# Another order of the steps of the last four tiles in a decoder layer, on every engine

### Which function is being tuned?

```python
# x (16,128,512); scan over axis 1, 16 states per feature
def attn(x, W_dbc, b_dbc, W_dt, b_dt, A_log, D):
    A = -jnp.exp(A_log)
    deltaBC = x @ W_dbc.T + b_dbc
    delta_lo, Bmat, Cmat = deltaBC[..., :128], deltaBC[..., 128:144], deltaBC[..., 144:]
    delta = jax.nn.softplus(delta_lo @ W_dt.T + b_dt)
    deltaA = jnp.exp(delta[..., None] * A)
    BX = delta[..., None] * Bmat[:, :, None, :] * x[..., None]
    _, hs = jax.lax.associative_scan(_scan_combine, (deltaA, BX), axis=1)
    return jnp.einsum('blds,bls->bld', hs, Cmat) + D * x

def xattn(h, mem, mask):                 # mem (16,128,512), mask (16,128)
    scores = jnp.einsum('bsd,bmd->bsm', h, mem) / sqrt(512)
    attn = softmax(jnp.where(mask[:, None, :], scores, -1e30), axis=-1)
    return where(any(mask, -1)[:, None, None], jnp.einsum('bsm,bmd->bsd', attn, mem), 0)

def ffn(x, factors, bias):               # factors (8,512,512)
    return jnp.einsum('btd,rde->bte', x, factors) / sqrt(8) + bias

x = layernorm(x + attn(x, ...))          # "1" in the names of the steps
x = layernorm(x + xattn(x, ctx, mask))   # "2"
x = layernorm(x + ffn(x, factors, bias)) # "3"
```

### What does the change do?

New slots for the steps of tiles 12 to 15, most by one slot and some by more; the loop's end is raised so that it holds them. No instruction is added or taken away, and no wait or buffer differs. A step that isn't in a tile's old entry (tile 12 has none) had the slot of `FINISH`. What changes on each queue, with the unit order left as it was:

- tile 12: x1_norm, x1T, z2_shift, x2_norm, x2T, x2T_copy and the four FFN steps one slot earlier (its mean still in slot 235, ahead of the norm); its z3_norm behind tile 14's x1_norm and tile 13's z2_mean.
- VectorE: tile 15's z1_mean ahead of tile 14's max; tile 13's z3_norm ahead of tile 15's z2_stats.
- PE: tile 14's readout ahead of tile 15's scores; tile 15's pT ahead of tile 13's ffn3 (and still ahead of tile 14's x2T); tile 15's ffn0 ahead of tile 14's ffn3.
- ScalarE: tile 15's pT_copy behind tile 14's x2T_copy.

```diff
@@ -79,12 +79,22 @@
               x2T_copy=17, ffn0=18, ffn1=19, ffn2=20, ffn3=21, z3_stats=21, z3_mean=22, rstd2=23, z3_norm=25,
               store_out=23, load_ctxT=9, load_ctx=13)
 LATE = {
-    13: dict(z2_mean=12, rstd1=12, z2_shift=14, x2_norm=15, x2T=18, x2T_copy=18, ffn0=19, max=7, rstd0=0,
-            x1_norm=3, x1T=5, x1T_copy=5, scores=6, probs=7, ffn1=21, ffn2=23, ffn3=23, z3_stats=24, z3_mean=25,
-            store_out=28, rstd2=24, z3_norm=26),
-    14: dict(z3_mean=23, probs=9, x1T=6, store_out=24, rstd1=14, pT_copy=12),
-    15: dict(ffn1=20, ffn2=20, pn=9, readout=13, rstd2=24, rstd0=0, x2T_copy=18, probs=9, rv=9, pT=11, pT_copy=11,
-            z2_stats=11, z2_mean=13, rstd1=12, z2_shift=14, x2_norm=16, x2T=15, ffn0=17, x1_norm=2, ffn3=20, max=7),
+    12: dict(z1_stats=0, z1_mean=2, rstd0=0, x1_norm=2, x1T=4, x1T_copy=5, scores=6, max=6, probs=8, rv=8, pn=9,
+            pT=10, pT_copy=10, readout=11, z2_stats=11, z2_mean=12, rstd1=12, z2_shift=13, x2_norm=15, x2T=15,
+            x2T_copy=16, ffn0=17, ffn1=18, ffn2=19, ffn3=20, z3_stats=21, z3_mean=22, rstd2=23, z3_norm=26,
+            store_out=23),
+    13: dict(z1_stats=0, z1_mean=2, rstd0=0, x1_norm=3, x1T=5, x1T_copy=5, scores=6, max=7, probs=7, rv=8, pn=9,
+            pT=10, pT_copy=10, readout=11, z2_stats=11, z2_mean=12, rstd1=12, z2_shift=14, x2_norm=15, x2T=16,
+            x2T_copy=15, ffn0=19, ffn1=21, ffn2=21, ffn3=23, z3_stats=24, z3_mean=24, rstd2=23, z3_norm=25,
+            store_out=24),
+    14: dict(z1_stats=2, z1_mean=2, rstd0=1, x1_norm=3, x1T=6, x1T_copy=5, scores=6, max=6, probs=9, rv=10, pn=9,
+            pT=10, pT_copy=12, readout=11, z2_stats=11, z2_mean=12, rstd1=13, z2_shift=14, x2_norm=15, x2T=15,
+            x2T_copy=15, ffn0=18, ffn1=19, ffn2=20, ffn3=21, z3_stats=21, z3_mean=23, rstd2=28, z3_norm=24,
+            store_out=19),
+    15: dict(z1_stats=0, z1_mean=1, rstd0=4, x1_norm=2, x1T=5, x1T_copy=5, scores=7, max=7, probs=9, rv=8, pn=9,
+            pT=8, pT_copy=12, readout=13, z2_stats=11, z2_mean=13, rstd1=12, z2_shift=15, x2_norm=16, x2T=15,
+            x2T_copy=18, ffn0=16, ffn1=21, ffn2=22, ffn3=23, z3_stats=21, z3_mean=24, rstd2=24, z3_norm=26,
+            store_out=22),
 }
 FACTORS = (4, 46)
 
@@ -93,7 +103,7 @@
     return UNIT_NO[t + IT - 1, C - 1, t] + LAG
 
 
-END = finish(NT - 1) + 34
+END = finish(NT - 1) + 60
 
 
 def project_slot(step, t):
```

### What does the profiler show before the change?

The page is one execution under the profiler, slowest core; times in us unless marked ns, Lnnn a source line. Parts: engine busy times, 40 slices in busy tenths (PEclk is TensorE's granted clock), DMA queues, the critical chain, the costliest instruction groups (busy, mean ns, idle before and its releaser), DMA issues.

```text
span 478.6 us, 8926 instructions
## 1 busy us (share of the span) xinstructions
PE 442.3 (92%) x3302; PEld 371.4 (78%) x3302; DVE 409.3 (86%) x593; ACT 393.1 (82%) x742; POOL 371.2 (78%) x340
## 2 busy tenths in 40 slices
PE   8788898989999999999999999999999999989695
PEld 7678898978787878888787878888787777777542
DVE  3968897888989898998989898998989999997733
ACT  3979888989898988989898989989898978795321
POOL 3766798888879798887879798887878898988410
PEclk9799999999999999999999999999999999999999
DMA  6492747410323231312323131302322112130201
GB/s 190 142 367 67 242 133 242 141 38 24 131 69 133 68 132 45 114 41 77 125 66 133 67 132 47 121 36 77 122 68 89 66 68 66 46 111 0 90 10 56
DMA packets 20317, 47.79 MB, mean 100 GB/s; under 512 B 2673, under 2 KB 3153, under 8 KB 18610
## 3 DMA queue, kind: packets, MB, share of 16 engines
q1 hardware_dynamic: 19698, 46.64, 28.5%
q10 hardware_dynamic: 576, 0.59, 0.5%
HBM read 42.89 MB, written 4.33 MB: 99 GB/s over the span
## 4 chain that ended last, share of the span: by engine, by line
PE 60%; DVE 26%; ACT 6%; issue 5%; POOL 1%; DMA 1%; SPq 0%; POOLq 0%; DVEq 0%; ACTq 0%
DVE h_sb L889 18%; PE bx_ps L563 14%; PE y_ps L563 13%; PE at_ps L704 9%; PE at_ps L563 4%; PE pj_ps L563 3%; PE pj_ps L596 3%; PE pj_ps L671 3%; PE pj_ps L573 3%; DVE st_sb L823 2%; PE pj_ps L579 2%; ACT a_sb L459 2%; PE at_ps L688 2%; ACT prod_sb L473 2%; DVE prod_sb L813 1%
## 5 line engine op out<-in xcount | busy, mean ns | idle before, releaser
L415 POOL TENSOR_TENSOR h_sb<-h_sb,C_sb 128x512 f32<-128x512 f32 x256 | 321.2, 1276 | 40.8 <-DVE h_sb L889 39.2
L889 DVE TENSOR_TENSOR_SCAN h_sb<-a_sb,bx_ps 128x512 f32<-128x512 f32 x256 | 304.4, 1205 | 15.8 <-PE bx_ps L563 12.3
L459 ACT ACTIVATE a_sb<-delta_sb,A_sb 128x508 f32<-128x508 f32 (+3 forms) x304 | 189.0, 642 | 0.8 <-DVE delta_sb L790 0.5
L473 ACT ACTIVATE prod_sb<-dx_sb,BC_sb 128x512 f32<-128x512 f32 x240 | 170.2, 712 | 1.4 <-PE bx_ps L563 1.4
L563 PE MATMUL bx_ps<-ident_sb,prod_sb 128*128 128x128 f32 x1024 | 158.1, 278 | 13.3 <-DVE h_sb L889 10.5
L563 PEld LDWEIGHTS bx_ps<-ident_sb,prod_sb 128*128 128x128 f32 x1024 | 119.2, 142 | 63.2 <-issue 35.2
L563 PE MATMUL y_ps<-ident_sb,h_sb 128*128 128x128 f32 x1024 | 153.2, 273 | 0.1
L563 PEld LDWEIGHTS y_ps<-ident_sb,h_sb 128*128 128x128 f32 x1024 | 119.8, 141 | 0.8 <-issue 0.5
L388 POOL TENSOR_TENSOR rstd_sb<-ve_sb,mhalf_sb 128x1 f32<-128x1 f32 x48 | 26.3, 548 | 52.6 <-DVE ve_sb L829 51.4
L704 PE MATMUL at_ps<-F_sb,x2T_sb 128*128 128x512 f32 x96 | 49.1, 593 | 0.0
L823 DVE BATCH_NORM_STATS2 st_sb<-at_ps 128x6 f32<-128x512 f32 x24 | 16.7, 696 | 19.8 <-PE at_ps L688 13.9
(11 more groups left out here) (134 smaller groups left out, 428.5 us busy)
## 6 DMA issues: line engine op xcount, KB each, us to landing
C_sb<-c_spread SPq DMA_DIRECT2D x13, 1024.0 KB, 4.8
delta_sb<-in_factors SPq DMA_DIRECT2D x32, 256.0 KB, 4.1
xT_in<-in_xT SPq DMA_DIRECT2D x16, 256.0 KB, 5.2
x_in<-in_x SPq DMA_DIRECT2D x16, 256.0 KB, 5.4
ctxT_in<-in_ctxT SPq DMA_DIRECT2D x14, 256.0 KB, 2.9
ctx_in<-in_ctx SPq DMA_DIRECT2D x14, 256.0 KB, 2.7
out<-o_sb SPq DMA_DIRECT2D x14, 256.0 KB, 2.1
C_sb<-c_spread SPq DMA_DIRECT2D x2, 768.0 KB, 4.2
```

The lines of the kernel that those rows point to most:

```text
L415: nc.gpsimd.tensor_tensor(h, h, C_sb[:, v.i % 2, v.n, :], ALU.mult).then_inc(hc_ready, 1)
L459: nc.scalar.activation(a_sb[:, g % RA, 0:n, r, 1:], delta_sb[:, c, lanes(i)[0]:lanes(i)[-1] + 1, 1:], ACT.Exp, scale=A_sb[:, c, s:s + 1]). ...
L473: nc.scalar.activation(prod_sb[:, n % RP, r, :], dx_sb[:, j % IT, :], ACT.Copy, scale=BC_sb[:, j, s:s + 1]).then_inc(prod_ready, 1)
L889: nc.vector.tensor_tensor_scan(h_sb[:, k % RH, :], flat(a_sb[:, v.group % RA, v.n, :, :]), bx_ps[:, k % 2, :], 0.0, ALU.mult, ALU.add).the ...
```

### What were the times without the change?

| | before |
|---|---|
| median of 3 runs | 481.47 us (480.77 to 481.79) |
| the profiled execution | 480.39 us, its span 478.6 us |
| PE busy | 442.3 us (92%) |
| VectorE (DVE) busy | 409.3 us (86%) |
| ScalarE (ACT) busy | 393.1 us (82%) |
| GpSimd (POOL) busy | 371.2 us (78%) |

### Faster or slower?

Change in run time: -0.35%.

| | before | after |
|---|---|---|
| median (20 runs each) | 481.81 us (480.07 to 483.91) | 480.28 us (478.75 to 481.72) |
| ratio | | 0.9965, 95% interval 0.9954 to 0.9975 |
| span of the profiled execution | 478.6 us | 477.9 us |

A forecast was written before the change was run, and what follows sets the result against it. The prediction took the last 50 us to be bound by tile 15's chain of dependent steps on in-order engines. Terms 0.6 + 0.73 + 0.7 + 0.7 - 0.3 = 2.4 us saved; 481.5 - 2.4 = 479.0 us, range 477.8 to 480.4.

The forecast's parts named there:

- Tile 14's norm ahead of tile 12's output norm: VectorE: tile 14's first norm no longer held by the output norm (447.55 to 448.28); 0.73 us saved.
- Tile 15's mean ahead of tile 14's maximum: VectorE: tile 15's rstd is ready when the maximum ends, so its first norm loses a 0.66 us GpSimd wait; 0.7 us saved.
- Tile 12's FFN one slot earlier: PE: tile 12's second norm, transpose and FFN fill holes of 0.62 and 0.17 us; last scans about 0.6 us earlier.
- Tile 13's output norm out of the way of tile 15's second mean: VectorE: the norm no longer stands between tile 15's second statistics and mean, a 0.71 us hold; 0.7 us saved.
- The probability copy behind tile 14's x2 copy: ScalarE: tile 15's copy of transposed probabilities waits behind a copy of about 0.6 us, partly hidden; 0.3 us lost.
- The way to the slow side: PE idles on unready steps at new positions, delaying tile 15's readout beyond the head start; about 482.6 us, slower 0.05.
- The last FFN: PE: tile 15's 3.60 us FFN loses its wait; one tile 14 step inside fits room left by 1.53 us idle.

### Why the forecast of a gain was right and its sum too large

The forecast was 2.4 us saved (479.0 us, range 477.8 to 480.4; its terms give 2.43 us, and 481.47 - 2.43 is 479.0, where the rounded figures that it prints give 479.1). The kernel took 480.28 us instead of 481.81 us; by the ratio of the runs that is 1.7 us less (1.2 to 2.2); in the traces the tail, from the scan of slot 246 to the start of the last output norm, fell from 47.30 to 45.86 us, by 1.44 us. So the direction held, the time lay just inside the upper edge of the range, and the sum was 0.7 to 1 us too large. That it came so near is in part luck: the cost of a copy's place was put about 0.8 us too low, and an item that was left out, worth 0.84 us, made up for it.

**The main cause** is VectorE's queue at two places. With tile 14's first norm put ahead of tile 12's output norm alone, the tail fell by 0.93 us; with tile 15's first mean put ahead of tile 14's maximum as well, by 1.55 us, as much as with all entries of the new table (1.44 us). All the others together added nothing, though some of them gained and some lost.

**Tile 14's norm ahead of tile 12's output norm** was forecast at 0.73 us, the length of the output norm. It was worth 0.95 us at the norm's start: the output norm, which started 3.66 us behind the last scan, had also waited for its rstd (the reciprocal standard deviation, which GpSimd computes); tile 14's norm in that place starts at 3.44 us, 0.22 us sooner. Before, GpSimd finished that rstd, the second of these two, at 447.51 and the output norm started at 447.55:

```profile
446.45 1.06 POOL L388 TENSOR_TENSOR rstd_sb<-ve_sb,mhalf_sb 128x1 f32<-128x1 f32 x2
```

Everything behind the output norm had waited along. An item in an ordered queue holds the next one by its own wait and its work.

**Tile 15's mean ahead of tile 14's maximum** was forecast at 0.7 us and gave 0.62 us. The hop from a mean to the norm by way of GpSimd leaves VectorE idle for 0.66 us each time; placed before the maximum, it runs while PE does the scores. The reason why it reaches the end is one that the forecast hadn't named: tile 14's row factor (on VectorE, from the sum of its exponentials) stands behind tile 15's norm, and tile 14's probabilities, readout and statistics need it before VectorE comes to tile 15's maximum.

**Tile 12's FFN one slot earlier** was forecast at 0.6 us, from two holes of 0.62 and 0.17 us in PE's timeline. This step failed: alone it moved the tail by 0.06 us (ratio 1.0001, 0.9988 to 1.0014). Moving the steps up also put a second FFN step, 0.86 us, ahead of the scan's next transpose, which therefore came no earlier. Behind it PE had one step less to do, and then waited 0.97 us for ScalarE instead of 0.23 us. The transposes of the last scan did come 0.8 us earlier, but VectorE had steps of its own in front of that scan, and it started only 0.07 us earlier. A hole is only a gain if what fills it would otherwise have stood in front of the step that counts.

**Tile 13's output norm out of the way of tile 15's second mean** was forecast at 0.7 us. In the trace it returned 0.60 us between statistics and mean, but only because the readout came late enough for the norm to end 0.2 us before its statistics.

**The probability copy behind tile 14's x2 copy** was forecast to cost 0.3 us. This was the largest error of size, together with the tile 12 term. Tile 15's maximum came 2.19 us earlier, its readout's statistics only 0.79 us: 1.40 us lost. The forecast counted the length of the x2 copy (0.60 us) and not what that copy waits for, a PE transpose that in turn stands behind an FFN step of 0.86 us. Of the 1.40 us the copy's place accounts for 1.07 us. With the copy put back alone the tail fell by 0.32 us, because tile 13's output norm then held the statistics; with that norm moved behind the mean as well, by 1.07 us. The other 0.33 us stayed in that kernel: a step of tile 13's FFN (0.86 us) now stands between tile 15's probability transpose and tile 14's x2 transpose on PE, and the readout comes behind both. The norm's place alone was not tried; in the new kernel's trace the norm ends 0.23 us before the statistics start, so it holds nothing up there. So the price of the copy's place depends on where that norm stands: 0.32 us or 1.07 us.

**An item that the forecast left out** is tile 14's readout ahead of tile 15's scores. Tile 15's maximum stood on VectorE behind the statistics of that readout. Put back in the new kernel, it cost 0.84 us, 0.17 us of them a wait of the scores for their load. In the new kernel it makes up for more than half of the 1.40 us.

Read from the last scan on, the sum is 0.95 + 1.03 (together 1.98 at tile 15's first norm) + 0.21 (2.19 at its maximum) - 1.40 + 0.60 = 1.39 us, 1.37 at the end, and 0.07 us ahead of it: 1.44. The middle of this isn't additive by item: the early start of tile 15's norm is partly waited away at the row factor and regained by the readout's place.

**The way to the slow side** was that steps not yet ready would make PE idle. It happened, but for 0.22 us ahead of tile 15's probability transpose and 0.85 us ahead of its readout, less than the head start of 2.19 us at its maximum.

**The last FFN** was forecast to lose its wait and to take in one step of tile 14, in the room left by PE's 1.53 us of idleness ahead of tile 15's x2 transpose. The step cost nothing, but not for that reason: it stood behind that transpose before as well, only ahead of tile 15's FFN and not inside it, and the stretch from the transpose to the last statistics took 6.07 us in both kernels, with PE never idle. And of the wait ahead of the transpose 0.94 us are left. Two steps of tile 14's FFN, 0.86 us each, stand behind it; one of them put ahead of it would save about 0.86 us, by an estimate from these rows that no run tested.

The Trainium skill, PSUM — Partial Sum Buffer, "Engine vs sequencer instructions", says that the queues of ScalarE, VectorE and GpSimd are strictly first in, first out, and that matmuls start and complete in program order. By that rule, an early place for a step that isn't ready delays all behind it. The traces agree: the copy of 0.27 us on ScalarE came at 461.99, though its transpose had started at 459.83 and takes 0.33 us, since the x2 copy in front of it waited until 461.50.

### What carries over to other kernels?

When steps are reordered on in-order queues, price an item at its wait plus its length, and follow the wait one queue further back, since the step that it waits for may itself stand behind others. A hole in a busy engine is worth nothing if the work that fills it also lies ahead of the step that the critical chain needs: ask which step comes earlier, not how much idle time vanishes. Put the start of a multi-engine hop (a statistic that goes to another engine and back) ahead of the next thing that waits, and test entries of a reordering one by one and in pairs: here two of them were the whole gain, and the place of a third could only be priced together with a fourth (put back alone it gave 0.32 us, with the other 1.07 us).

### What did the runs show of the hardware beside that?

The tail repeats closely where the runs as a whole don't. The runs of one kernel lie 3 to 4 us apart (480.07 to 483.91 us, 478.75 to 481.72 us), and the profiled ones differed by 0.72 us ahead of the changed stretch, yet in all eight traces the first statistics behind the last scan began 1.39 us after it, and tile 14's first norm began at 4.39 us in both kernels with the old order there and at 3.44 us in all six with the new one. Tails worked out from the traces ahead of the runs were met within 0.06 us in five of six; the sixth missed by 0.25 us, 0.17 us of it a wait for a load. The hop from VectorE's mean to GpSimd's power of one column and back left VectorE idle for 0.66 or 0.67 us each time that nothing stood in between.
